# Loading each tile's expert weights from DRAM in place of copying them from weights kept on chip

**Trace summary.** One profiled execution on the slowest core, in us unless ns is written; L12 is line 12 of the kernel. 1 busy time (PEld: TensorE's weight loads), 2 busy tenths in 40 slices (PEclk: granted clock), 3 DMA queues, 4 the chain that ended last, 5 costly groups with the idle time before them and its releaser, 6 DMA issues. The chain is left out here.

```text
span 148.7 us, 4005 instructions
## 1 busy us (share of the span) xinstructions
PE 129.9 (87%) x1085; PEld 118.9 (80%) x1090; DVE 118.2 (79%) x549; ACT 110.2 (74%) x381; POOL 92.3 (62%) x126
## 2 busy tenths in 40 slices
PE   0998799979779878876997999999999999999990
PEld 0365587878769866655996999999999999999980
DVE  0669878999998899959998997888787887888620
ACT  3364877989888565357687788888888888888750
POOL 7348883388788775777752786545555555555563
PEclk9999999999999999998799999999999999999998
DMA  5799999998111121353211532212222222210100
GB/s 118 176 400 409 421 444 406 430 390 197 60 39 39 55 60 55 72 135 94 58 37 36 130 108 87 70 53 72 75 60 70 62 63 74 71 38 18 40 28 0
DMA packets 12149, 19.53 MB, mean 131 GB/s; under 512 B 2241, under 2 KB 8900, under 8 KB 11616
## 3 DMA queue, kind: packets, MB, share of 16 engines
q1 hardware_dynamic: 9392, 14.72, 29.9%
q0 software_dynamic: 2304, 4.37, 9.3%
q10 hardware_dynamic: 432, 0.20, 0.6%
HBM read 14.36 MB, written 5.37 MB: 133 GB/s over the span
## 5 line engine op out<-in xcount | busy, mean ns | idle before, releaser
L487 POOL DMA_INDIRECT out<-ob,oidx x39 | 39.3, 1007 | 32.2 <-DVE ob L927 30.1
L632 ACT ACTIVATE act<-bank,w1s 128x128 f32<-128x128 f32 x156 | 44.5, 368 | 11.6 <-PE bank L1158 11.6
L1158 PE MATMUL bank<-htt,w1s 128*128 128x128 f32 x312 | 42.3, 279 | 1.3 <-issue 0.8
L1234 PE MATMUL bank<-w2s,act 128*128 128x128 f32 x312 | 42.2, 279 | 0.3 <-ACT act L632 0.3
L1158 PEld LDWEIGHTS bank<-htt,w1s 128*128 128x128 f32 x312 | 38.7, 195 | 2.4 <-issue 1.7
L445 POOL DMA_INDIRECT table<-rows,slot x32 | 32.8, 1024 | 11.3 <-issue 9.8
L1234 PEld LDWEIGHTS bank<-w2s,act 128*128 128x128 f32 x312 | 38.8, 196 | 0.5 <-ACT act L632 0.5
L909 DVE COPY w1s<-w 128x516 f32 x39 | 18.7, 480 | 9.3 <-ACT act L632 7.2
L556 ACT ACTIVATE hln<-hx 128x128 f32<-128x128 f32 x39 | 19.6, 505 | 0.2 <-DMA hx<-table 0.2
L913 DVE COPY w2s<-w 128x512 f32 x39 | 18.2, 466 | 0.1
L927 DVE SCALAR_TENSOR_TENSOR ob<-bank,gp,xz 128x128 f32<-128x128 f32 x39 | 13.3, 340 | 4.2 <-PE bank L1234 4.2
(11 more groups left out here) (142 smaller groups left out, 202.2 us busy)
## 6 DMA issues: line engine op xcount, KB each, us to landing
hx<-table SPq DMA_DIRECT2D x39, 67.0 KB
w<-in_w SPq DMA_DIRECT2D x1, 2064.0 KB, 18.3
w<-in_w SPq DMA_DIRECT2D x1, 2048.0 KB, 22.7
xs<-in_x SPq DMA_DIRECT2D x3, 512.0 KB, 7.6
ct<-in_ctx_t SPq DMA_DIRECT2D x1, 1024.0 KB, 11.3
cn<-in_ctx_n SPq DMA_DIRECT2D x1, 1024.0 KB, 13.7
out<-ob,oidx POOLq DMA_INDIRECT x39, 2.3
table<-zrow SPq DMA_DIRECT2D x1, 536.0 KB, 26.9
```

Source lines behind the costliest of these rows:

```text
L487: nc.gpsimd.indirect_dma_start(out=out, out_offset=bass.IndirectOffsetOnAxis(ap=oidx[u][:, 0:1].bitcast(U32), axis=0), in_=ob[u][:, :], in ...
L632: last = nc.scalar.activation(act[u][:, cs], up_ps[u][:, cs], ACT.Gelu, bias=w1s[u][:, F + c:F + c + 1])
L1158: last = nc.tensor.matmul(up_ps[u][:, cs], w1s[u][:, cs], htt[u][:, :], start=True, stop=True)
L1234: last = nc.tensor.matmul(dn_ps[u][:, 0:D], act[u][:, cs], w2s[s % STEP][:, cs], start=(c == 0), stop=(c == FC - 1))
```

**Old kernel.**

| | before |
|---|---|
| time, median (lowest to highest) | 150.63 us (150.53 to 154.31) |
| profiled execution: its time, its span | 150.4 us, 148.7 us |
| TensorE matmul busy | 129.9 us (87%) |
| VectorE busy | 118.2 us (79%) |
| ScalarE busy | 110.2 us (74%) |
| W1 copies on VectorE (L909), 39 | 18.7 us, 480 ns each |
| W2 copies on VectorE (L913), 39 | 18.2 us, 466 ns each |
| read from HBM, written | 14.36 MB, 5.37 MB |

**Task.**

```python
# x: 32 x 128 tokens of width 128; E = 8 experts, F = 512
x = x + tanh(g_xattn) * cross_attention(layernorm(x), ctx, mask, W_merge, b_merge)
h = layernorm(x).reshape(4096, 128)
probs = softmax(h @ Wr)                      # 128 x 8
e = argmax(probs);  p_max = max(probs)
y = gelu(h @ W1[e] + b1[e], exact) @ W2[e] + b2[e]   # W1[e]: 128 x 512, W2[e]: 512 x 128
x = x + tanh(g_ffn) * p_max * y
```

**Change tried.** The resident arrays `w1` and `w2`, their two loads of 2 MB and VectorE's copies are gone. SyncE loads the W1 and W2 slices of each of the 39 tiles from DRAM, at register offsets, straight into four `w1s` and six `w2s` buffers, in one order with the loads of the tiles' rows: W1 of tile s, W2 of tile s, rows of tile s+1. A W1 load waits for gelu of the tile four back, a W2 load for the down product of the tile six back; TensorE waits for the loads.

```diff
--- before.py
+++ after.py
@@ -37,6 +37,8 @@
 RA = -(-NA // STEP)
 RB = -(-NB // STEP)
 NO = 6
+W1N = UN + 1
+NW = TILES
 EROW = 8
 
 REGION = TOKENS + P
@@ -80,8 +82,6 @@
         cn = sb("cn", [P, B, D])
         ct = sb("ct", [P, B, S])
         mk = sb("mk", [P, B, S], U8)
-        w1 = sb("w1", [P, E, F + FC])
-        w2 = sb("w2", [P, E, F])
         b2 = sb("b2", [P, E, D])
 
         wm_wr_sb = sb("wm_wr_sb", [P, D + E])
@@ -195,7 +195,7 @@
         xz = [sb(f"xz{u}", [P, D]) for u in range(STEP)]
         hln = [sb(f"hln{u}", [P, D]) for u in range(UN)]
         htt = [sb(f"htt{u}", [P, P]) for u in range(UN)]
-        w1s = [sb(f"w1s{u}", [P, F + FC]) for u in range(UN)]
+        w1s = [sb(f"w1s{u}", [P, F + FC]) for u in range(W1N)]
         w2s = [sb(f"w2s{u}", [P, F]) for u in range(STEP)]
         act = [sb(f"act{u}", [P, F]) for u in range(UN)]
         oidx = [sb(f"oidx{u}", [P, 1], I32) for u in range(NO)]
@@ -280,8 +280,8 @@
         tables_b = sem("tables_b")
         tile_in = [sem(f"tile_in{u}") for u in range(STEP)]
         normed_t = sem("normed_t")
-        w1_staged = sem("w1_staged")
-        w2_staged = sem("w2_staged")
+        w1_in = [sem(f"w1_in{u}") for u in range(W1N)]
+        w2_in = [sem(f"w2_in{u}") for u in range(STEP)]
         staged = sem("staged")
         t_turned = sem("t_turned")
         t_up = sem("t_up")
@@ -329,8 +329,6 @@
             load_x(4)
             for what, i in [("mask", 3), ("ct", 3), ("cn", 3)]:
                 load_in(what, i)
-            sp.dma_start(w1[:, :, :], w_1).then_inc(w_in, 16)
-            sp.dma_start(w2[:, :, :], w_2).then_inc(w_in, 16)
             sp.dma_start(b2[:, :, :], b_2.partition_broadcast(P)).then_inc(w_in, 16)
 
             sp.wait_ge(consts, 1)
@@ -356,21 +354,56 @@
                 sp.dma_start(hx[s % STEP][:, :],
                              table[bass.ds(starts[row_of(s)[1]], P), :]).then_inc(tile_in[s % STEP], 16)
 
-            sp.wait_ge(tables_a, 1)
-            for s in range(NA):
+            experts = []
+
+            def load_experts(s):
+
+                row, _ = row_of(s)
+                _, values = nc.values_load_multi_w_load_instructions(
+                    (e_ai if s < NA else e_i)[0:1, row, 0:STEP], engines=(mybir.EngineType.SP,), min_val=0, max_val=E - 1,
+                    skip_runtime_bounds_check_because="experts are sums of seven comparisons")
+                experts[:] = values
+
+            def load_w1(s):
+                if s >= W1N:
+                    sp.wait_ge(gelu_done, s - (W1N - 1))
+                e = experts[row_of(s)[1]]
+                sp.dma_start(w1s[s % W1N][:, :],
+                             w_1[:, bass.ds(e, 1), :].rearrange("p o f -> p (o f)")).then_inc(w1_in[s % W1N], 16)
+
+            def load_w2(s):
+                if s >= STEP:
+                    sp.wait_ge(dn_done, s - (STEP - 1))
+                e = experts[row_of(s)[1]]
+                sp.dma_start(w2s[s % STEP][:, :],
+                             w_2[:, bass.ds(e, 1), :].rearrange("p o f -> p (o f)")).then_inc(w2_in[s % STEP], 16)
+
+            def load_rows(s):
+                if s == NA:
+                    sp.wait_ge(tables_b, 1)
                 if row_of(s)[1] == 0:
                     load_starts(s)
                 if s == 0:
                     sp.wait_ge(zero_out, 16)
                     sp.wait_ge(row_out_a, 16 * GA * G)
-                load(s)
-            sp.wait_ge(tables_b, 1)
-            for s in range(NA, TILES):
-                if row_of(s)[1] == 0:
-                    load_starts(s)
                 if s == NA:
                     sp.wait_ge(row_out_b, 16 * (B - GA * G))
                 load(s)
+
+            sp.wait_ge(tables_a, 1)
+            load_rows(0)
+            load_experts(0)
+            load_w1(0)
+            load_rows(1)
+            load_w2(0)
+            for s in range(1, TILES):
+                if s < NW:
+                    if row_of(s)[1] == 0:
+                        load_experts(s)
+                    load_w1(s)
+                    load_w2(s)
+                if s + 1 < TILES:
+                    load_rows(s + 1)
 
         @block.gpsimd
         def _(pool):
@@ -630,7 +663,7 @@
                 for c in range(FC):
                     cs = slice(P * c, P * c + P)
                     last = nc.scalar.activation(act[u][:, cs], up_ps[u][:, cs], ACT.Gelu,
-                                                bias=w1s[u][:, F + c:F + c + 1])
+                                                bias=w1s[s % W1N][:, F + c:F + c + 1])
                 last.then_inc(gelu_done, 1)
 
             for s in range(1, TILES + 1):
@@ -899,19 +932,6 @@
                 nc.vector.scalar_tensor_tensor(xz[v][:, :], b2[:, bass.ds(e, 1), :].rearrange("p o f -> p (o f)"),
                                                hx[v][:, C_GATE:C_GATE + 1], hx[v][:, 0:D], ALU.mult,
                                                ALU.add).then_inc(staged, 1)
-
-            def stage_weights(s):
-                v = s % STEP
-                e = experts[row_of(s)[1]]
-
-                if s >= UN:
-                    dve.wait_ge(gelu_done, s - (UN - 1))
-                nc.vector.tensor_copy(w1s[s % UN][:, :],
-                                      w1[:, bass.ds(e, 1), :].rearrange("p o f -> p (o f)")).then_inc(w1_staged, 1)
-                if s >= STEP:
-                    dve.wait_ge(dn_done, s - (STEP - 1))
-                nc.vector.tensor_copy(w2s[v][:, :],
-                                      w2[:, bass.ds(e, 1), :].rearrange("p o f -> p (o f)")).then_inc(w2_staged, 1)
 
             def finish(s):
                 u, v, w = s % UN, s % STEP, s % NO
@@ -986,6 +1006,9 @@
                 one_hot(i - 2)
                 if i < NG + 1:
                     residual(i - 1)
+                if i == NG + 1:
+                    dve.wait_ge(tables_a, 1)
+                    load_experts(e_ai[0:1, 0, 0:STEP])
                 if i < NG:
                     invert_sums(i)
                 select_rank(i - 2)
@@ -1008,20 +1031,15 @@
                     table_first_experts()
                 if i == GA + 3:
                     table_first_starts()
-                if i == NG:
-                    dve.wait_ge(w_in, 48)
-                    dve.wait_ge(tables_a, 1)
-                    load_experts(e_ai[0:1, 0, 0:STEP])
-                    stage_weights(0)
 
 
             count_all()
+            dve.wait_ge(w_in, 16)
             stage(0)
             for s in range(TILES + 4):
                 if 1 <= s < TILES:
                     next_experts(s)
                     stage(s)
-                    stage_weights(s)
                 if s >= 4:
                     finish(s - 4)
                 if s == 1:
@@ -1150,12 +1168,12 @@
             def up(s):
                 u = s % UN
                 pe.wait_ge(t_up, s + 1)
-                pe.wait_ge(w1_staged, s + 1)
+                pe.wait_ge(w1_in[s % W1N], 16 * (s // W1N + 1))
                 if s >= UN:
                     pe.wait_ge(gelu_done, s - (UN - 1))
                 for c in range(FC):
                     cs = slice(P * c, P * c + P)
-                    last = nc.tensor.matmul(up_ps[u][:, cs], w1s[u][:, cs], htt[u][:, :], start=True, stop=True)
+                    last = nc.tensor.matmul(up_ps[u][:, cs], w1s[s % W1N][:, cs], htt[u][:, :], start=True, stop=True)
                 last.then_inc(up_done, 1)
 
             def busy(to, n):
@@ -1224,7 +1242,7 @@
             def down(s):
                 u = s % UN
                 pe.wait_ge(gelu_done, s + 1)
-                pe.wait_ge(w2_staged, s + 1)
+                pe.wait_ge(w2_in[s % STEP], 16 * (s // STEP + 1))
                 if s == 2:
                     pe.wait_ge(counts_read, 2)
                 if s >= UN:
```

**Outcome.** Change in run time: +10.5%.

The changed kernel takes 167.0 us (165.88 to 167.72) where the one before took 151.24 us in the same comparison: 1.105 times as long, 95% interval 1.095 to 1.116. In the ratios, and in the times of the experiments, an execution over 1.5% longer than the fastest of its kernel is left out, as the one of 154.31 us before the change. The profiled execution's span grew from 148.7 to 165.9 us.

A forecast was written before the change was run, and what follows sets the result against it. The prediction took the load order to bind: (4.2 + 1.9) / 3 = 2.03 us a tile against TensorE's 1.90. Some 38 tiles at 0.13 us add 5 us, contention 1, the seam gives 1 back: 155.5 us, range 149.5 to 167.

The forecast's parts named there:

- VectorE's copies are off the path: Tile loop: VectorE, busy 20.57 us of 25, isn't the limit, so removing its two weight copies gains only about 1 us.
- The 1 us that was to be gained at the seam between attention and tiles: Where attention meets the tile loop: removing VectorE's first weight copies was to save about 1 us.
- The bandwidth is just enough, 1.73 us of 1.90: Tile loop: weights need 1.24 us at 423 GB/s, other transfers 0.49, together 1.73 of 1.90 us, 9% to spare.
- The order binds: Tile loop: rows issued after an older gelu and both weights arrive late; the loop over three tiles takes 2.03 us a tile.
- SyncE's term in the rows' way: Rows' way to landing in the tile loop: one issue of 0.43 us, within 4.2 us in all.
- The way to 165 us: Tile loop: if small and large packets share the DMA engines badly, a tile takes 2.3 us and the kernel 165.

**Why the prediction was wrong in size and right in direction.**

The main cause of the loss is SyncE, the engine that issues the loads. It has to issue three loads a tile, 0.52, 0.52 and 0.56 us apart, and to read the registers for them. With half the weight bytes and no semaphore to wait for, that alone took 2.03 us a tile, more than TensorE's 1.90 us. In the changed kernel it stands inside a loop besides: the W1 load waits for gelu of the tile four back, and the rows, one tile ahead, stand behind both weights, so SyncE can't work ahead and its time adds to the rows' way. A turn, the time from one tile's transpose to the next one's, went from 1.90 to 2.37 us: 30 turns, 14.2 of 16.9 us by which the last tile came later.

Both parts were taken away in turn. With rows issued three tiles ahead and eight buffers for W1 and W2 ("the order freed" below) the kernel took 155.9 us in place of 167.0, so 11.1 of some 16 us came back. With one issue a tile less on top of that a turn was 1.90 us from the twelfth tile on, where three issues had 2.03 us, whether W2 was left out (151.5 us in all) or came in one load with W1 (154.8 us, of which 4.1 us were lost once, at the start of the loop).

Point by point:

- **VectorE's copies are off the path: right.** VectorE's busy time fell from 20.57 to 8.87 us of 25 and nothing came of it. The 1 us that was to be gained at the seam between attention and tiles didn't come: the first tile's transpose was 0.6 us later.
- **The bandwidth is just enough, 1.73 us of 1.90: shown only for the merged load.** With W1 and W2 in one load, of twice as long rows, the full bytes moved at 346 to 390 GB/s beside turns of 1.896 us. The separate loads moved 316 to 330 GB/s at a DMA share of 0.98 to 0.99 with the order freed; 0.98 of a turn of 2.09 us is 2.05 us, more than the 1.73 us forecast and more than 1.90. So the bytes of the separate loads may have been a second limit there; halving them moved the turn by 0.03 us, from 2.09 to 2.06. In the changed kernel's own order the bytes count through the rows' landing: with half of them it took 159.3 us in place of 167.0.
- **The order binds: right in kind.** The prediction had the rows of tile s+1, issued after gelu of tile s-4 and behind the weights, as the thing that arrives late, in a loop over three tiles. ScalarE's wait on the rows is the largest that reaches TensorE (23.2 us), the same order of the rows without weight loads cost nothing (151.6 us, 1.003 times the kernel before), and rows three tiles ahead took the time to 157.4 us.
- **The step that failed is SyncE's term in the rows' way.** The sum put the loop at 0.43 us for one issue, 3.75 us for latency and queue and 1.9 us for ScalarE, 6.1 us for three tiles. On average over 28 tiles the trace has 0.44 us from the end of gelu to the W1 issue that waits for it, for which the sum had nothing, 1.37 us from the W1 issue to that of the rows, 3.64 us from there to normalization and 1.70 us to the end of gelu (2.02 us in the kernel before, from 102.39 to 104.41 us): 7.14 us, or 2.38 us a turn, where 2.03 had been forecast. SyncE's two parts are 1.81 us in place of 0.43, 1.4 us more; the other two were 0.3 us shorter than forecast. The rows are the third issue of three, 1.08 us behind the first at the least, and where SyncE reads registers or stands still in between it is up to 3.58 us.
- **What the sum left out altogether is SyncE's pace.** Two reads of register values in six tiles, 0.73 us each, and stalls of about a microsecond stand beside the three issues. With half loads and no wait on any semaphore SyncE took 12.2 us for six tiles. That is why freeing the order gave back only 11.1 us of the 16, and why half the bytes with the order freed still took 154.4 us at a DMA share of 0.66.
- **The way to 165 us came near by its number, not by its mechanism.** The prediction had 2.3 us a tile and 165 us if small and large packets shared the engines badly. The time was 167.0 us, but with the same loads and bytes and the order freed a turn was 2.09 us, so the sharing alone doesn't make 2.3 us.

On the reads of registers, the Trainium skill ("DMA: Bandwidth & Descriptors", section "Latency and other measured facts") puts the floor of a tensor load, which fills registers, at about 600 ns; the trace of the changed kernel has 0.71 to 1.28 us for those in the loop, median 726 ns, none under that floor, so it agrees. The same page of the Trainium skill says in "Rules for kernel authors" that many small transfers should be put together into one large one, as those under 64 KB pay mostly overhead. The loads merged here were of 256 KB; the loop's pace still went the way of the rule (1.896 us a turn against 2.03 in the same 27 turns). I put the gain down to issue time, since halving the bytes of the separate loads moved the turn by 0.03 us only; that isn't shown for the full bytes.

That the DMA engines' bandwidth alone makes the loss falls with one pair of runs of the same bytes and the same freed order: W1 and W2 as two half loads took 154.4 us, W1 alone as one full load 151.5 us.

What stays open: whether the shorter rows of the separate loads, at a DMA share of 0.98, would let a turn of 1.90 us through if SyncE were faster; whether the 0.52 us go with the issue or with the 128 rows that every load here moves, as no run changed the one without the other; and why SyncE stands still for about a microsecond beyond the register reads. The 4.1 us that the merged load lost at its start aren't open: TensorE stood still for 2.25 us, for weights whose load was issued behind SyncE's wait of 3.5 us for the later tiles' tables, and most of the rest is the lower clock after that, 0.66 from 86 to 91 us.

**What to carry to other kernels.**

Add up the issuing engine's own time per turn, from the start of one issue to the start of the next and with its register reads, and set it beside the pace of the busiest compute engine; an engine that shows no wait and no busy time can be the limit, as SyncE here at 2.03 us a tile. Where one queue serves several streams, a wait for one stream's buffer delays all that stand behind it, so small loads that the chain needs soon go well ahead of the large ones. A DMA share near 1.0 isn't by itself proof that bandwidth is the limit (turns of 2.09 and 2.06 us stood beside shares of 0.98 and 0.66): halve the bytes with the number of loads kept, and drop one load with the bytes kept, and see which one moves the time.

**What the runs showed of the hardware.**

- A DMA with a register offset shows as 0.33 us on SyncE, but the next one starts 0.51 to 0.57 us behind it at the least.
- The same DMA share stood beside different rates: at 0.98 to 0.99 the separate loads moved 316 to 330 GB/s, while one load of 514 KB moved 346 to 390 GB/s at 1.00 to 1.04.
- The landing of 67 KB went from 4.0 to 1.8 us by the profile's medians when the weight loads ahead of it in the queue were halved, from 258 and 256 KB to 128 KB each; from the issue to the normalization of these rows it was 3.64 and 2.47 us on average.
- Behind a standstill of 2.25 us TensorE's granted clock was 0.66 of 2.4 GHz on average from 86 to 91 us, so part of the stretch ran at 1.2 GHz, and eight matmuls that take 1.06 us at a clock of 1.00 took 1.89 us.
